# Two attention loops of an audio tower: the maxima are subtracted ahead of the transposes, and one exponential covers four heads

## The chip, the core and the metric

The kernel runs on one core of a Trainium2 chip. TensorE multiplies matrices and turns tiles, VectorE, ScalarE and GpSimd work element by element, SyncE starts DMAs, and GpSimd starts the indirect ones. Each engine takes its instructions in order and waits on semaphores. The metric is the device time of one execution in microseconds, lower is better; the median of several runs counts.

## The reference, cut to what matters

Input x is (16, 256, 256) in float32. Two layers follow each other. Layer 0 mixes pairs of tokens by a convolution, takes a layer norm, attends causally in a window of 64 keys, and runs a mixture of 16 experts (two per token) beside a shared one. Layer 1 attends causally within chunks of 128 tokens and runs 64 experts, three per token. Both attentions have 16 heads of 16 columns. What the change touches is, for each head:

```python
scores = jnp.where(valid, q @ k.T / 4, -inf)      # 128 queries x 128 keys, one item of the batch
attn = softmax(scores, axis=-1)
out = attn @ v
out = out.transpose(0, 2, 1, 3).reshape(B, S, D) @ Wo.T
```

## The kernel before, in words

**Tiling.** A batch item has 128 tokens, one per partition. The loops of layer 0 and layer 1 (`pairs(L0)`, `pairs(L1)`) go over `PAIRS` = 8 pairs of items, with t = 0, 1 inside a pair. `skewed_loop` (L82) runs a body for i = 0 to 9, in which a step for pair i+2, i+1, i, i-1 or i-2 is done when there is such a pair. Each engine has its own body with its own written order, and semaphores that count tie them; a wait holds all that stands behind it on its engine. Between the two loops stand shared MLP groups and the 16 experts (L1017 to L1071), behind the second the 64 experts (L1105 to L1134). None of that is touched.

**Banks.** PSUM has eight banks: four hold scores (`score_bank`, four heads each), one the mixed values (`mix_bank`), two the tokens and projections (`front_bank`), and one, `back_bank`, all of the rest in turn. The order on it is written in `back_order`. A job on it waits (`back_job`) until each earlier one was freed.

**One t of a pair.** `scores` (L839) fills four banks. On VectorE `greatest` (L1459) adds the mask to four heads of a bank, writes them to `probs` and keeps the negated maximum of each row. On ScalarE `exponentials` (L1204) takes four exponentials of 128x128 with the maximum as bias and the row's sum as a second output. TensorE turns the four (`turn_probs`, L847) into the same bank, ScalarE copies the bank to `probsT` (`keep_turned`, L1213), and `values` (L862) multiplies with v in strips of 32 columns. The next scores need all four banks copied. VectorE takes the reciprocal of the sums (`invert`, L1468), TensorE turns it (`turn_inverse`, L876) and spreads it over each head's rows (`spread_inverse`, L884), and VectorE's `normalise` (L1475) multiplies. `project_out` (L894), `residual` (L1481), layer norm (`residual_stats`, `expert_input`) follow.

**Routing.** `turn_ffn_in` (L903) and `route` (L911) give the logits, `choose` (from L1503) picks experts in a chain of small operations on VectorE, `weigh` and `count` (L921) follow, `place` (L1566 to L1581) works out the slots, and GpSimd's `scatter` (L669) writes the rows with four (layer 1: six) indirect DMAs a pair. `expert_input` of a pair waits until the scatter of the pair before has landed, as both use `ffn_in`. GpSimd also does `ln_scale` (L649, L651: the power for a layer norm), in layer 0 `affine` (L658, L661) and `add_input` (L677).

**Order before, per body i.** TensorE: scores(i,0), values(i-1,1), spread(i-1), count(i-2), V(i), turns 0,0, project_out(i-1), turns 0,1, turn_x(i+2), turns 0,2 and 0,3, scores(i,1), values(i,0), turn_normed(i+1), conv(i+2,0), turns 1,0, turn_ffn_in(i-1), Q(i+1), route(i-1), turns 1,1, K(i+1), turns 1,2, conv(i+2,1), turns 1,3, turn_inverse(i). VectorE: four `greatest` of t=0, front_b(i+1), normalise(i-1), place(i-2), front_c(i+1), residual(i-1), front_d(i+1), statistics(i-1), invert(i,0), four `greatest` of t=1, expert_input(i-1), mix_tokens, choose(i-1), weigh(i-1), invert(i,1), mix_tokens, token_stats(i+2). Steps for i+2, front_b and conv are layer 0's alone.

## Time and profile before

| | us |
|---|---|
| median of three runs | 1392.87 (1391.71 to 1394.64) |
| profiled execution | 1382.1 |
| its span, first to last instruction | 1380.2 |
| PE busy | 1166.3 (85%), 7488 instructions |
| ACT busy | 536.5 (39%), 1928 instructions |
| DVE busy | 482.9 (35%), 2616 instructions |
| POOL busy | 323.0 (23%), 319 instructions |

The profile comes from one execution on the chip. PE is TensorE's matmul stream, PEld its weight loads, DVE VectorE, ACT ScalarE, POOL GpSimd. A line number is that of the kernel above. The granted clock is a share of 2.4 GHz. Attention of layer 0 lies between about 65 and 308 us, that of layer 1 between 590 and 870.

### The profile page before, as it was taken

The page shows a single profiled execution, that of the slowest core. Times are in us where ns is not written, and L with a number is a line of the kernel's source. Part 1 is how long each engine was busy: PE and PEld are TensorE (multiplying, and loading weights), DVE is VectorE, ACT ScalarE, POOL GpSimd, SP SyncE. Part 2 cuts the span into 40 slices and gives each one's busy share as a digit, 9 for nine tenths or more (in the row PEclk, how much of TensorE's full clock was granted, in tenths as well). Part 3 has the DMA queues.
Part 4 walks back from the last instruction along what each step waited for, and adds up shares of the span by engine and source line. Part 5 has one row for each costly group of instructions (what it writes and reads, how often), then busy time and mean ns, then how long its engine had stood idle before and what let it go on. Part 6 is the DMA issues. An engine that isn't in the chain of part 4 may idle for free.

```text
span 1380.2 us, 24855 instructions
## 1 busy us (share of the span) xinstructions
PE 1166.3 (85%) x7488; PEld 948.1 (69%) x7488; DVE 482.9 (35%) x2616; ACT 536.5 (39%) x1928; POOL 323.0 (23%) x319
## 2 busy tenths in 40 slices
PE   6288888759899999868777773799999999999995
PEld 5176676535566666446555552799999999999995
DVE  3256776531122223225656553112121212121211
ACT  1287777721111111167767670222222222323231
POOL 2113334221123333200233212112121212112221
PEclk9699999859999999989888885799999999999998
DMA  9900000000465663360000002499999999999993
GB/s 325 341 24 32 31 31 28 17 12 30 139 143 121 145 146 77 80 244 1 23 23 13 8 8 67 144 317 299 319 296 319 297 316 300 316 299 316 300 296 77
DMA packets 148821, 218.09 MB, mean 158 GB/s; under 512 B 9604, under 2 KB 117094, under 8 KB 148737
## 3 DMA queue, kind: packets, MB, share of 16 engines
q1 hardware_dynamic: 129824, 197.18, 42.1%
q0 software_dynamic: 18944, 20.28, 8.8%
q8 instruction: 25, 0.41, 0.1%
q14 instruction: 28, 0.22, 0.0%
HBM read 178.51 MB, written 45.19 MB: 162 GB/s over the span
## 4 chain that ended last, share of the span: by engine, by line
PE 62%; DVE 10%; ACT 8%; issue 7%; DMA 5%; SPq 4%; POOL 3%; POOLq 0%; DVEq 0%; ACTq 0%
PE bank L1119 17%; PE bank L1132 16%; PE bank L1060 5%; ACT probs L1204 4%; DVE probs L1459 4%; PE bank L1071 3%; PE bank L1017 3%; PE bank L839 3%; SPq L519 2%; PE bank L815 2%; PE bank L1134 2%; POOL rows L669 2%; ACT probsT L1213 2%; PE bank L847 2%; PE bank L1027 2%
## 5 line engine op out<-in xcount | busy, mean ns | idle before, releaser
L1357 ACT ACTIVATE dhidT<-bank,b1T 128x128 f32<-128x128 f32 x512 | 145.9, 368 | 335.8 <-PE bank L1119 335.8
L1119 PE MATMUL bank<-probsT,arena 128*128 128x128 f32 x2048 | 241.3, 276 | 0.0
L1119 PEld LDWEIGHTS bank<-probsT,arena 128*128 128x128 f32 x2048 | 235.9, 193 | 0.5 <-DVE probsT L1743 0.4
L1132 PE MATMUL bank<-arena,dhidT 128*128 128x256 f32 x1024 | 231.6, 379 | 0.0
L1204 ACT ACTIVATE probs<-probs,neg_max 128x128 f32<-128x128 f32 x512 | 198.1, 391 | 75.1 <-DVE neg_max L1459 75.1
L1132 PEld LDWEIGHTS bank<-arena,dhidT 128*128 128x128 f32 x1024 | 189.8, 190 | 23.2
L741 POOL DMA_INDIRECT stream<-probsT,slot_token x64 | 98.6, 1540 | 403.1 <-DMA stream<-probsT,slot_token 352.7
L1764 DVE TENSOR_SCALAR probsT<-bank,slot_gate 128x256 f32<-128x256 f32 x64 | 30.9, 483 | 384.8 <-PE bank L1134 384.8
L1459 DVE CUSTOM_DVE_ANT_0 probs<-bank,mask 128x128 f32<-128x128 f32 x512 | 111.2, 286 | 97.7 <-PE bank L839 97.7
L847 PE MATMUL bank<-ident,probs 128*128 128x128 f32 x512 | 85.5, 295 | 40.4 <-ACT probs L1204 40.0
L712 POOL DMA_INDIRECT stream<-arena,slot_token x48 | 72.5, 1511 | 175.0 <-DVE arena L1714 163.1
L669 POOL DMA_INDIRECT rows<-ffn_in,scatter_i x80 | 79.6, 995 | 136.2 <-DVE scatter_i L1581 113.8
L1060 PE MATMUL bank<-rowsT,arena 128*128 128x320 f32 (+1 forms) x384 | 109.3, 442 | 0.0
L847 PEld LDWEIGHTS bank<-ident,probs 128*128 128x128 f32 x512 | 64.7, 152 | 59.1 <-ACT probs L1204 52.8
L1213 ACT ACTIVATE probsT<-bank 128x512 f32<-128x512 f32 x128 | 74.4, 589 | 65.2 <-PE bank L847 64.8
L1204 ACT ACTIVATION_READ_ACCUMULATOR probs<-probs,neg_max 128x1 f32 x512 | 97.6, 191 | 0.0
L1060 PEld LDWEIGHTS bank<-rowsT,arena 128*128 128x128 f32 (+1 forms) x384 | 69.2, 183 | 33.0 <-issue 1.6
L1333 ACT ACTIVATE arena<-bank 128x320 f32<-128x320 f32 (+1 forms) x48 | 20.9, 436 | 165.2 <-PE bank L1060 165.2
L649 POOL TENSOR_SCALAR var_eps<-moments 128x2 f32<-128x2 f32 x40 | 9.2, 230 | 275.8 <-DVE moments L1405 275.6
L1071 PE MATMUL bank<-arena 128*128 128x256 f32 (+3 forms) x288 | 67.3, 382 | 0.8 <-DVE arena L1714 0.8
L839 PE MATMUL bank<-kT,qT 32*128 32x256 f32 x512 | 46.0, 478 | 19.9 <-ACT probsT L1213 17.5
L1071 PEld LDWEIGHTS bank<-arena 128*128 128x128 f32 (+3 forms) x288 | 48.2, 172 | 18.6 <-issue 5.4
(163 smaller groups left out, 1433.1 us busy)
## 6 DMA issues: line engine op xcount, KB each, us to landing
arena<-L_ffn_w SPq DMA_DIRECT2D x128, 1024.0 KB, 6.9
rows<-zeros SPq DMA_DIRECT2D x13, 1024.0 KB, 13.1
drows<-rows SPq DMA_DIRECT2D x64, 132.0 KB, 7.8
arena<-L_ffn_w_gate SPq DMA_DIRECT2D x16, 352.0 KB, 3.7
arena<-L_ffn_w_up SPq DMA_DIRECT2D x16, 352.0 KB, 4.4
early<-rows SPq DMA_DIRECT2D x16, 264.0 KB, 2.7
early<-x SPq DMA_DIRECT2D x8, 512.0 KB, 3.6
arena<-L_ffn_w_down SPq DMA_DIRECT2D x16, 256.0 KB, 3.2
```

The costliest lines, as they stand in the source:

```text
L669: g.indirect_dma_start(L.rows, bass.IndirectOffsetOnAxis(ap=scatter_i[:, k, t:t + 1], axis=0), ffn_in[:, t, :], None, bounds_check=L.E * L ...
L741: g.indirect_dma_start(stream, bass.IndirectOffsetOnAxis(ap=slot_token[:, u, 0:1], axis=0), dy[:, u % 2, :], None, bounds_check=N + NCT * ...
L839: last = pe.matmul(score_bank[b][:, 2 * m * P:2 * (m + 1) * P], qT[row:row + 32, m, t, :], kT[row:row + 32, m, t, :, :], start=True, stop= ...
L847: last = pe.transpose(score_bank[b][:, j * P:(j + 1) * P], probs[:, t, head(b, j), :], ident[:, :])
L1060: mm = pe.matmul(dst[0:m, 0:C0], w[:, c, f:f + m], rowsT[:, c, :], start=c == 0, stop=c == DC - 1)
L1071: mm = pe.matmul(bank[6 + (NCT * u + s) % 2][0:m, 0:D], hidT[u][0:fm, j, r:r + m], down_w[u][0:fm, j, :], start=j == 0, stop=j == NFT - 1)
L1119: mm = pe.matmul(bank[2 + 2 * (u % 2) + half][:, jj * P:(jj + 1) * P], w1_sb[u][:, c, j * P:(j + 1) * P], drowsT[:, u % 2, c, :], start=c ...
L1132: pe.matmul(bank[6 + u % 2][:, 0:D], dhidT[:, u % 2, j, :], w2_sb[u][:, j, :], start=j == 0, stop=False)
L1204: last = act.activation(probs[:, t, hd, :], probs[:, t, hd, :], ACT.Exp, scale=-1.0, bias=neg_max[:, t, hd:hd + 1], accum_out=exp_sum[:, t ...
L1213: act.activation(probsT[:, b, :], score_bank[b][:, :], ACT.Copy).then_inc(L.turned, 1)
L1357: last_ = act.activation(dhidT[:, u % 2, j, :], bank[2 + 2 * (u % 2) + half][:, jj * P:(jj + 1) * P], ACT.Gelu, bias=b1T[:, j, bass.ds(e, 1)])
L1459: last = dve.tensor_tensor_reduce(probs[:, t, hd, :], score_bank[b][:, j * P:(j + 1) * P], L.mask[:, :], -1.0, 3e38, ALU.add, ALU.min, neg ...
```

## The change

The maxima are no longer subtracted inside the exponential. For banks 0 and 2 GpSimd writes (negated maximum) - (negated score) for four heads in one operation; for banks 1 and 3 ScalarE does it with four `Identity` activations. TensorE turns these differences. One `Exp` activation per bank then replaces the copy of the turned scores to `probsT`. As the exponentials give no row sums any longer, `add_up` makes them: sixteen matmuls of `probsT` with `pick` (ones in the column of a head) in strips of 32 columns, once per t, on the back bank. `invert` takes the reciprocal of that 128x128 result straight from the bank, which replaces the turn and the copy of the reciprocals; `spread` has 128 rows in place of 16. The heads lie in `probs` by bank.

The bodies are put in another order. `turn_ffn_in`, `route`, `choose` and what hangs on them work on pair i-2 in place of i-1. `invert(i-1,1)` comes behind the first four `greatest`, `invert(i,0)` behind the second four. `project_out(i-1)`, `residual` and `expert_input(i-1)` move to the second half. On GpSimd the subtractions of t=1 come ahead of `scatter(i-2)` and `ln_scale(1, i-1)`, and `ln_scale(2, i+1)` and `add_input(i-2)` to the front. ScalarE's order becomes: less_greatest(0,1), keep_ffn_inT(i-2), less_greatest(0,3), keep_v, exponentials(0,0) and (0,1), the token copies, exponentials(0,2) and (0,3), keep_spread(i-1), less_greatest(1,1), keep_normedT(i+1), less_greatest(1,3), exponentials(1,0) and (1,1), keep_q, exponentials(1,2), keep_k, exponentials(1,3). The diff, cut to its core:

```diff
--- before.py
+++ after.py
-            order = [(0, INVERSE)]
-            for i in range(1, PAIRS + 2):
-                for p, k in ((i - 1, SPREAD), (i - 2, COUNT), (i - 1, OUT), (i - 1, TURN_FFN), (i - 1, ROUTE), (i, INVERSE)):
+            order = []
+            for i in range(PAIRS + 2):
+                for p, k in ((i - 1, SUM1), (i - 2, TURN_FFN), (i - 2, ROUTE), (i - 1, SPREAD), (i - 2, COUNT), (i, SUM0), (i - 1, OUT)):
                     if 0 <= p < PAIRS:
                         order += [(p, k)]
             return {job: n for n, job in enumerate(order)}
@@ -660,6 +657,13 @@
+            def less_greatest(L, i, t, b):
+
+                wait(pool, L.max_done, 8 * i + 4 * t + b + 1)
+                settle(pool, i)
+                g.tensor_tensor(probs[:, t, b, :, :], over(neg_max[:, t, b, :], 2, [P, HEADS_PER_BANK, P]), probs[:, t, b, :, :],
+                                ALU.subtract).then_inc(L.less_pool, 1)
+
...
             ln_scale(L0, 0, 0)
-            ln_scale(L0, 2, 1)
 
             def phase_a(i):
-                before_, next_, ahead = there(i - 1, PAIRS), there(i + 1, PAIRS), there(i + 2, PAIRS)
+                now, before_, next_ = there(i, PAIRS), there(i - 1, PAIRS), there(i + 1, PAIRS)
+                if now:
+                    less_greatest(L0, i, 0, 0)
+                    less_greatest(L0, i, 0, 2)
+                if next_:
+                    ln_scale(L0, 2, i + 1)
+                if there(i - 2, PAIRS):
+                    add_input(i - 2)
                 if next_:
                     affine(i + 1, False)
                     ln_scale(L0, 0, i + 1)
+                if now:
+                    less_greatest(L0, i, 1, 0)
+                    less_greatest(L0, i, 1, 2)
                 if there(i - 2, PAIRS):
                     scatter(L0, i - 2)
                 if before_:
                     ln_scale(L0, 1, i - 1)
-                    add_input(i - 1)
-                if ahead:
-                    ln_scale(L0, 2, i + 2)
                 if isinstance(i, int) and i == 1:
...
 
             def phase_c(i):
-                if there(i + 1, PAIRS):
+                now, before_, next_ = there(i, PAIRS), there(i - 1, PAIRS), there(i + 1, PAIRS)
+                if now:
+                    less_greatest(L1, i, 0, 0)
+                    less_greatest(L1, i, 0, 2)
+                if next_:
                     ln_scale(L1, 0, i + 1)
+                if now:
+                    less_greatest(L1, i, 1, 0)
+                    less_greatest(L1, i, 1, 2)
                 if there(i - 2, PAIRS):
                     scatter(L1, i - 2)
-                if there(i - 1, PAIRS):
+                if before_:
@@ -842,9 +859,9 @@
 
             def turn_probs(L, i, t, b):
 
-                wait(pe, L.exp_done, 8 * i + 4 * t + b + 1)
+                wait(pe, L.less_act if b % 2 else L.less_pool, 4 * i + 2 * t + b // 2 + 1)
                 for j in range(HEADS_PER_BANK):
-                    last = pe.transpose(score_bank[b][:, j * P:(j + 1) * P], probs[:, t, head(b, j), :], ident[:, :])
+                    last = pe.transpose(score_bank[b][:, j * P:(j + 1) * P], probs[:, t, b, j, :], ident[:, :])
                 last.then_inc(L.turn_full, 1)
 
             def values(L, i, t):
                 wait(pe, L.back_free, back(L, i, k))
 
-            def turn_inverse(L, i):
-
-                wait(pe, L.inv_done, 2 * i + 2)
-                back_job(L, i, INVERSE)
-                for t in range(2):
-                    last = pe.transpose(back_bank[0:HEADS, t * P:(t + 1) * P], exp_inv[:, t, :], ident[:, :])
+            def add_up(L, i, t):
+
+                if isinstance(i, int) and i == 0:
+                    pe.wait_ge(pick_ready, 3)
+                wait(pe, L.turned, 8 * i + 4 * t + SBANKS)
+                back_job(L, i, SUM0 + t)
+                for j in range(HEADS_PER_BANK):
+                    for b in range(SBANKS):
+                        last = pe.matmul(back_bank[b * STRIP:(b + 1) * STRIP, 0:P], pick[:, j, :], probsT[:, b, j * P:(j + 1) * P],
+                                         start=j == 0, stop=j == HEADS_PER_BANK - 1, skip_group_check=True)
                 last.then_inc(L.back_full, 1)
 
             def spread_inverse(L, i):
 
-                wait(pe, L.back_free, back(L, i, INVERSE) + 1)
+                wait(pe, L.back_free, back(L, i, SUM1) + 1)
                 back_job(L, i, SPREAD)
                 for m in range(DC):
-                    last = pe.matmul(back_bank[:, m * D:(m + 1) * D], own_rows[:, m * P:(m + 1) * P], exp_invT[:, :],
+                    last = pe.matmul(back_bank[:, m * D:(m + 1) * D], spread[:, m, :],
@@ -930,50 +952,53 @@
                         pe.wait_ge(router_in, 16 * ROUTER_LOADS)
 
                     ahead = L is L0 and there(i + 2, PAIRS)
+                    older = there(i - 2, PAIRS)
                     if now:
                         scores(L, i, 0)
                     if before_:
+                        add_up(L, i - 1, 1)
                         values(L, i - 1, 1)
-                        spread_inverse(L, i - 1)
-                    if there(i - 2, PAIRS):
-                        count(L, i - 2)
+                    if older:
+                        turn_ffn_in(L, i - 2)
                     if now:
                         project_v(L, i)
                         turn_probs(L, i, 0, 0)
-                    if before_:
-                        project_out(L, i - 1)
-                    if now:
                         turn_probs(L, i, 0, 1)
+                    if older:
+                        route(L, i - 2)
                     if ahead:
                         turn_x(i + 2)
                     if now:
                         turn_probs(L, i, 0, 2)
                         turn_probs(L, i, 0, 3)
+                    if before_:
+                        spread_inverse(L, i - 1)
+                    if ahead:
+                        conv(i + 2, 0)
+                    if older:
+                        count(L, i - 2)
+                    if now:
                         scores(L, i, 1)
+                        add_up(L, i, 0)
                         values(L, i, 0)
                     if next_:
                         turn_normed(L, i + 1)
-                    if ahead:
-                        conv(i + 2, 0)
                     if now:
                         turn_probs(L, i, 1, 0)
                     if before_:
-                        turn_ffn_in(L, i - 1)
-                    if next_:
-                        project_qk(L, i + 1, 0)
-                    if before_:
-                        route(L, i - 1)
+                        project_out(L, i - 1)
                     if now:
                         turn_probs(L, i, 1, 1)
                     if next_:
+                        project_qk(L, i + 1, 0)
+                    if now:
+                        turn_probs(L, i, 1, 2)
+                    if next_:
                         project_qk(L, i + 1, 1)
                     if now:
-                        turn_probs(L, i, 1, 2)
+                        turn_probs(L, i, 1, 3)
                     if ahead:
                         conv(i + 2, 1)
-                    if now:
-                        turn_probs(L, i, 1, 3)
-                        turn_inverse(L, i)
 
                 if L is L0:
@@ -1194,31 +1220,23 @@
                 act.activation(v_pad[:, :, :].rearrange("p g (s a d) -> p (g s) a d", a=4, d=HD)[:, :, 0:4:3, :],
                                bk[:, :].rearrange("p (g r d) -> p g r d", r=2, d=HD), ACT.Copy).then_inc(free, 1)
 
-            def exponentials(L, i, t, b):
-                if b == 0:
-
-                    wait(act, L.inv_done, 2 * i + t - 1)
+            def less_greatest(L, i, t, b):
+
                 wait(act, L.max_done, 8 * i + 4 * t + b + 1)
                 for j in range(HEADS_PER_BANK):
-                    hd = head(b, j)
-                    last = act.activation(probs[:, t, hd, :], probs[:, t, hd, :], ACT.Exp, scale=-1.0,
-                                          bias=neg_max[:, t, hd:hd + 1], accum_out=exp_sum[:, t, hd:hd + 1])
-                last.then_inc(L.exp_done, 1)
-
-            def keep_turned(L, i, t, b):
-                n = 8 * i + 4 * t + b
-
-                wait(act, L.turn_full, n + 1)
+                    last = act.activation(probs[:, t, b, j, :], probs[:, t, b, j, :], ACT.Identity, scale=-1.0,
+                                          bias=neg_max[:, t, b, j:j + 1])
+                last.then_inc(L.less_act, 1)
+
+            def exponentials(L, i, t, b):
+
+                wait(act, L.turn_full, 8 * i + 4 * t + b + 1)
                 wait(act, L.pv_done, 2 * i + t)
-                act.activation(probsT[:, b, :], score_bank[b][:, :], ACT.Copy).then_inc(L.turned, 1)
+                act.activation(probsT[:, b, :], score_bank[b][:, :], ACT.Exp).then_inc(L.turned, 1)
 
...
+            dve.memset(pick[:, :, :], 0.0).then_inc(pick_ready, 1)
+            dve.wait_ge(pick_ready, 1)
+            for j in range(HEADS_PER_BANK):
+                last = dve.memset(pick[:, j, j:STRIP:HEADS_PER_BANK], 1.0)
+            last.then_inc(pick_ready, 1)
+            for m in range(DC):
+                own = ident[:, :].rearrange("p (b n) -> p b n", b=SBANKS)[:, :, 2 * m:2 * m + 2]
+                last = dve.tensor_copy(spread[:, m, :].rearrange("p (b r d) -> p b r d", b=SBANKS, r=2),
+                                       over(own, 3, [P, SBANKS, 2, HD]))
+            last.then_inc(pick_ready, 1)
...
@@ -1455,17 +1480,15 @@
                 wait(dve, L.score_full, 2 * i + t + 1)
                 settle(dve, i)
                 for j in range(HEADS_PER_BANK):
-                    hd = head(b, j)
-                    last = dve.tensor_tensor_reduce(probs[:, t, hd, :], score_bank[b][:, j * P:(j + 1) * P],
+                    last = dve.tensor_tensor_reduce(probs[:, t, b, j, :], score_bank[b][:, j * P:(j + 1) * P],
                                                     L.mask[:, :], -1.0, 3e38, ALU.add, ALU.min,
-                                                    neg_max[:, t, hd:hd + 1])
+                                                    neg_max[:, t, b, j:j + 1])
                 last.then_inc(L.max_done, 1)
 
             def invert(L, i, t):
-                wait(dve, L.exp_done, 8 * i + 4 * t + 4)
-
-                wait(dve, L.back_full, back(L, i - 1, INVERSE) + 1)
-                dve.reciprocal(exp_inv[:, t, :], exp_sum[:, t, :]).then_inc(L.inv_done, 1)
+                assert not isinstance(i, int) or back(L, i, SUM0 + t) > back(L, i - 1, SPREAD)
+                wait(dve, L.back_full, back(L, i, SUM0 + t) + 1)
+                dve.reciprocal(inverse[:, t, :], back_bank[:, 0:P]).then_inc(L.back_free, 1)
 
             def normalise(L, i):
 
@@ -1602,45 +1625,43 @@
                 def body(i):
                     now, before_, next_ = there(i, PAIRS), there(i - 1, PAIRS), there(i + 1, PAIRS)
                     ahead = L is L0 and there(i + 2, PAIRS)
+                    older = there(i - 2, PAIRS)
                     if now:
-                        greatest(L, i, 0, 0)
-                    if there(i - 2, PAIRS) and L is L1:
-                        less_greatest(i - 2)
-                    if now:
-                        for b in range(1, SBANKS):
+                        for b in range(SBANKS):
                             greatest(L, i, 0, b)
+                    if before_:
+                        invert(L, i - 1, 1)
                     if next_ and L is L0:
                         front_b(i + 1)
                     if next_ and L is L1:
                         front_c(L1, i + 1)
+                    if older:
+                        choose(L, i - 2)
+                        if L is L0:
+                            weigh(L0, i - 2)
+                        else:
+                            less_greatest(i - 2)
+                    if next_ and L is L0:
+                        front_c(L0, i + 1)
                     if before_:
                         normalise(L, i - 1)
-                    if there(i - 2, PAIRS):
+                    if older:
                         if L is L1:
                             weigh(L1, i - 2)
                         place(L, i - 2)
-                    if next_ and L is L0:
-                        front_c(L0, i + 1)
+                    if next_:
+                        front_d(L, i + 1)
+                    if now:
+                        for b in range(SBANKS):
+                            greatest(L, i, 1, b)
+                    if ahead:
+                        mix_tokens(i + 2, 0)
+                    if now:
+                        invert(L, i, 0)
                     if before_:
                         residual(L, i - 1)
-                    if next_:
-                        front_d(L, i + 1)
-                    if before_:
                         residual_stats(L, i - 1)
-                    if now:
-                        invert(L, i, 0)
-                        for b in range(SBANKS):
-                            greatest(L, i, 1, b)
-                    if before_:
                         expert_input(L, i - 1)
-                    if ahead:
-                        mix_tokens(i + 2, 0)
-                    if before_:
-                        choose(L, i - 1)
-                        if L is L0:
-                            weigh(L0, i - 1)
-                    if now:
-                        invert(L, i, 1)
                     if ahead:
                         mix_tokens(i + 2, 1)
                         token_stats(i + 2)

```

## Rows read from the trace of the kernel before

**Rows 1.** Windows, a pair each: length, PE, PEld, DVE, ACT, POOL, clock, DMA.

```profile
138.61:167.90 29.29, 24.74 (x210) 20.10 (x211) 20.66 (x124) 22.34 (x86) 10.62 (x13) 0.94 0.10 36
708.69:739.50 30.81, 24.11 (x186) 18.34 (x186) 17.94 (x113) 20.82 (x82) 7.83 (x10) 0.83 0.03 11
```

**Rows 2.** Groups in that pair, loop 0: busy us, mean ns, idle before.

```profile
L1204 ACT ACTIVATE probs<-probs,neg_max 128x128 f32<-128x128 f32 x32 | 12.4, 393 | 3.2 <-DVE neg_max L1459 3.2
...
L1204 ACT ACTIVATION_READ_ACCUMULATOR probs<-probs,neg_max 128x1 f32 x32 | 6.1, 192 | 0.0
...
L1213 ACT ACTIVATE probsT<-bank 128x512 f32<-128x512 f32 x8 | 4.7, 590 | 3.6 <-PE bank L847 3.6
```

**Rows 3.** Timeline of TensorE, loop 0: start, duration (us), line, operation, [idle before].

```profile
143.32 3.41 PE L823 MATMUL bank<-wT,normedT 128*128 128x256 f32 x8
...
153.23 1.15 PE L839 MATMUL bank<-kT,qT 32*128 32x256 f32 x16 [0.69 <-ACT probsT L1213]
154.31 1.08 PE L862 MATMUL bank<-probsT,v_pad 128*32 128x128 f32 x32
155.32 0.66 PE L804 MATMUL bank<-ident,normed 128*128 128x128 f32 x4
...
158.80 0.65 PE L903 MATMUL bank<-ident,ffn_in 128*128 128x128 f32 x4 [0.66 <-DVE ffn_in L1412]
159.29 1.89 PE L815 MATMUL bank<-normedT,wT 128*128 128x256 f32 x8
161.02 0.96 PE L911 MATMUL bank<-router,ffn_inT 128*128 128x16 f32 x8
```

**Rows 4.** Timeline of GpSimd in the same pair.

```profile
144.24 1.27 POOL L658 TENSOR_TENSOR early<-early,gamma 128x512 f32<-128x512 f32 x1 [3.84 <-DVE early L1412]
145.77 1.27 POOL L661 TENSOR_TENSOR h<-early,beta 128x512 f32 x1 [0.26 <-POOL early L658]
```

**Rows 5.** Timeline of VectorE, the two forms of reciprocal.

```profile
152.20 0.25 DVE L1468 RECIPROCAL exp_inv<-exp_sum 128x16 f32<-128x16 f32 x1
...
163.47 0.17 DVE L1511 RECIPROCAL rsmall<-rsmall 128x2 f32<-128x2 f32 x1
```

**Rows 6.** Timeline of VectorE, steps of both loops.

```profile
144.07 0.69 DVE L1475 TENSOR_TENSOR mixedT<-bank,inv_rows 128x512 f32<-128x512 f32 x1
...
145.95 1.12 DVE L1572 TENSOR_SCALAR validf<-posf 128x4 f32<-128x4 f32 x1
...
149.24 0.69 DVE L1481 TENSOR_TENSOR h<-h,bank 128x512 f32 x1
...
154.55 0.29 DVE L1459 CUSTOM_DVE_ANT_0 probs<-bank,mask 128x128 f32<-128x128 f32 x1 [2.10 <-PE bank L839]
...
157.94 0.73 DVE L1412 TENSOR_SCALAR ffn_in<-h,moments,rstd 128x256 f32 x2
...
162.02 0.19 DVE L1503 TENSOR_TENSOR logits<-bank,rb 128x32 f32<-128x32 f32 x1 [3.02 <-PE bank L911]
...
166.46 0.16 DVE L1557 TENSOR_TENSOR weight<-top_v,rsmall 128x4 f32<-128x4 f32 x1
...
290.92 0.17 DVE L1572 TENSOR_SCALAR validf<-posf 128x4 f32<-128x4 f32 x1
...
703.95 0.29 DVE L1503 TENSOR_TENSOR logits<-bank,rb 128x128 f32<-128x128 f32 x1 [5.07 <-PE bank L911]
...
707.23 0.19 DVE L1535 TENSOR_TENSOR running<-earlier,chosen 128x64 bf16<-128x64 bf16 x1
...
715.87 0.29 DVE L1566 COPY count_sb<-bank 128x128 f32<-128x128 f32 x1
...
718.54 0.16 DVE L1581 TENSOR_TENSOR scatter_i<-slotf,tmpf 128x6 int32<-128x6 f32 x1
```

**Rows 7.** Timeline of GpSimd, loop 1: first scatter issue, last rstd.

```profile
719.58 1.07 POOL L669 DMA_INDIRECT rows<-ffn_in,scatter_i  x1 [3.83 <-DVE scatter_i L1581]
...
727.39 0.72 POOL L651 TENSOR_TENSOR rstd<-var_eps,half_neg 128x2 f32<-128x2 f32 x1
```

111 lines of the change are left out of this document (52 added, 59 removed).

## The prediction

> **What bounds the kernel now.** I read the slices of the span first, then the table by stretches, then the timelines of single pairs on each engine. The change touches only the two attention loops, about 65 to 308 us and 590 to 870 us. Everything between and behind them is left as it is. Loop 0 takes 29.29 us for a pair in the middle, loop 1 30.81 us [rows 1]. In such a pair no engine is full: TensorE is busy 24.74 us at a mean granted clock of 0.94 (24.11 at 0.83 in loop 1), ScalarE 22.34, VectorE 20.66, GpSimd 10.62 [rows 1]. So a pair is paced by chains of hand-overs between queues that each keep one order. ScalarE's largest part is the exponentials: 32 of 393 ns and as many accumulator reads of 192 ns. They follow each other about 0.385 us apart, some 12.3 us a pair, and the eight copies of transposed scores add 8 x 0.59, with 3.6 us idle before them [rows 2]. TensorE waits for them in places; that is the part the change relieves. The other thing to see is TensorE's clock: eight matmul records of 128x256 take 1.89 us at 2.4 GHz and 3.41 us at 1.2 GHz, and the slow ones stand behind a pause of TensorE [rows 3].
>
> **The change part by part.**
>
> ScalarE. Removed per pair: 12.3 us of exponentials, and the copy of the reciprocals. Added: 16 plain activations of 128x128 for half the banks. No row shows that form; an exponential with its read repeats after 0.385 us, so 16 cost at most 6.2 us, and without the read (spans 393 against 192) perhaps 4.2. The eight copies become eight exponentials of the same 128x512 shape; I keep 0.59 us, because both are one activation over the same bank [rows 2]. ScalarE falls from 22.3 to about 15 us and leaves every long chain.
>
> GpSimd. Added: four 128x512 subtractions a pair. The product with gamma has that shape, two operands and a broadcast, and takes 1.27 us [rows 4], so 5.1 us a pair; GpSimd goes to 15.7 us in loop 0, far from full. Its order matters more: the two subtractions of t=1 now stand ahead of `scatter` of pair i-2, with its four (six) DMA issues, and ahead of `ln_scale(1, i-1)`. Both therefore wait for the second set of maxima.
>
> TensorE. Added: 32 small matmuls a pair in column strips, in the shape of `values`, whose 32 records take 1.08 us and of which the next group starts 1.01 behind [rows 3]: 2 x 1.01. The turn of the reciprocals goes (under half a microsecond), the spreading matmuls keep their columns. Net about +1.7 us of work, 26.5 us in a pair of loop 0.
>
> VectorE. The reciprocal of 128x16 takes 0.25 us and one of 128x2 0.17 us [rows 5]: 14 columns cost 0.087 us, 6.2 ns a column. The new one has 128 columns, so 0.17 + 126 x 6.2 ns = 0.95 us, twice a pair. The lower end is the 0.29 us of a 128x128 pass such as a maximum's [rows 6]; I take 0.95, since it comes from the same operation. The Trainium skill (VectorE: DVE Perf Modes, First, the fixed hardware budget) says that the reciprocal divides iteratively "with a repeat count of 8"; that speaks for a price by column of this size, and no row shows 128 columns. By an estimate of eight repeats at that page's clock of 0.96 GHz it would be about 1.2 us instead, and each loop some 0.3 to 0.5 us a pair longer.
>
> The order on VectorE and TensorE is the part that decides. In before, `choose` of pair i-1 stands at the end of a body, filled in while TensorE has Q, K and transposes to do. After it, `choose` of pair i-2, `front_c`, `normalise`, `place` and `front_d` all stand between the two sets of maxima. `choose` needs `route(i-2)`. That needs `turn_ffn_in(i-2)`, which is behind `add_up(i-1,1)` on the one back bank, so it waits until `invert(i-1,1)` has freed it. And `invert` waits behind sixteen maxima. Follow this ring for loop 0:
> - scores to first maximum: 153.23 to 154.55, 1.32 [rows 3, 6]; sixteen maxima, 154.55 to 157.94, 3.39 [rows 6]; reciprocal 0.95;
> - TensorE: turn of the expert input 0.49 (158.80 to 159.29), V 1.73 (159.29 to 161.02), two banks of transposes 2 x 0.49, router 0.96 [rows 3]: 4.16;
> - `choose` and `weigh`, 162.02 to 166.62: 4.60; `normalise`, `place` and a pair of statistics, 144.07 to 149.24: 5.17, of which about 0.95 is a small operation held up beside GpSimd (below); `front_d` 0.73 [rows 6];
> - sixteen maxima 3.39, one `mix_tokens` and the reciprocal: 4.7. TensorE sits before `project_out`, because the back bank is only freed by `invert(i,0)` behind these maxima;
> - TensorE: `project_out`, Q, K and a convolution 4 x 1.73, with three banks of transposes 3 x 0.49: 8.39, and then the next scores.
>
> The sum is 1.32 + 3.39 + 0.95 + 4.16 + 4.60 + 5.17 + 0.73 + 4.7 + 8.39 = 33.4 us. TensorE now pauses longer, ahead of the expert input, of `turn_normed` and of `project_out`; a slow stretch costs 3.41 - 1.89 = 1.5 us [rows 3]. One lies in before's 29.29. With one on the ring I get 34.4 when half a microsecond is taken off for hand-overs that overlap. That is +5.1 us over 29.29 for six pairs: +31.
>
> Loop 1's ring goes through GpSimd, since `expert_input(i-1)` needs the scatter of i-2 landed and `ln_scale(1, i-1)` done. It runs: three sets of maxima before bank 2 is ready 2.64, subtraction 1.27, hand-over 0.3; first scatter issue to the rstd, 719.58 to 728.11, 8.53 [rows 7]; expert input 0.73, maxima 3.39, reciprocal 0.95, TensorE as above 4.2; `choose` 703.95 to 707.42, 3.5; `normalise` and `weigh` 1.2, `place` 715.87 to 718.70, 2.83, `front_d` 0.73 [rows 6, 7]. That is 30.3; with hand-overs 0.7 and a slow stretch 1.5, 32.5 against 30.81: +1.7 for seven pairs, +12. Behind the last pair of loop 1, TensorE, VectorE and GpSimd run one after the other. There the sum, its reciprocal, and the expert input, router and `choose` of pair 6 are new ahead of the last scatter, partly beside other waits: +5. The first two pairs have no router stage, and ScalarE's relief counts there: -3 together. Total 31 + 12 + 5 - 3 = +45 us. The new constants are made on VectorE before the loads of the first microseconds have landed, so at no cost; without that cover they would be about 1 us.
>
> The profiled execution took 1382.1 us (span 1380.2), which is 10.8 below the median 1392.87. So +45 is 1427 for that execution and 1438 for the median.
>
> **A contention that could add.** GpSimd's product ran 144.24 to 145.51 and its addition 145.77 to 147.04. A comparison of four columns on VectorE that began at 145.95 took 1.12 us where its like takes 0.17; `normalise`, which reads PSUM and one SBUF tile, took its usual 0.69 beside the product, and the product its usual 1.27 [rows 4, 6]. So small operations with all operands in SBUF are held until GpSimd is through, and maxima (PSUM and mask) should not be. [...]
>
> **The rivals.**
> 1. Faster: TensorE's work paces the pairs. What speaks for it is ScalarE's fall by 7 us and that TensorE's waits in before are mostly for ScalarE. Its place is the second half of a body. If `choose` and `place` fit beside other work after all, a pair takes TensorE's 26.5 us plus 1 of gaps, 27.5 in both loops: -1.8 x 7 and -3.3 x 7, -36, 1357. It decides once VectorE's stretch from router result to `front_d` is under about 6 us; the rows give 10.5. Against it: VectorE's queue is strict here. 0.10.
> 2. The rings are as described but the reciprocal is a 0.29 us pass: four or five tenths to 1.3 us less a pair in each, and less idling: about +22, 1415. 0.15, still slower.
> 3. Maxima are held beside the subtractions: two of 1.27 us per pair on the ring, more than 16 x 2.5 = +40 on top, 1478. 0.07.
> 4. The change doesn't do what it says, with the relief and the longer ring cancelling within 3 us: 0.04.
>
> **How the numbers follow.** The forecast of 1438 has 0.64 (with slow stretches from none to three a pair, 1422 to 1462), the short reciprocal 0.15, contention 0.07, faster 0.10, no change 0.04. A difference of 0.2% is about the least that can be told from none here. So slower 0.86, same 0.04, faster 0.10. The range leaves out the faster case, no change and most of contention: 1402 to 1470.
>
> **What would show it.** Right: pairs of 33 to 36 us in loop 0 and 32 to 34 in loop 1; ScalarE at half its share; the 128x128 reciprocal near 0.95 us; TensorE idle before the turn of the expert input, released by the reciprocal; the second maxima beginning only behind `place` and `front_d`; in loop 1 `ffn_in` waiting for scatter or rstd. Wrong: pairs below 29 us; second scores and maxima starting as early in a pair as before; a reciprocal of 0.3 us; or maxima longer than 0.29 us beside GpSimd.

## The result, and the profile after

The changed kernel takes 1428.89 us, the median of four runs (1425.01 to 1429.12). The kernel before took 1392.29 beside it. The ratio is 1.0269, with a 95% interval of 1.0244 to 1.0294. The forecast was slower, 1438.0, with a range of 1402 to 1470.

The profiled execution took 1428.66 us, with a span of 1426.9. The table splits the span of four executions, two of each kernel, by events of TensorE's timeline: the first turn of tokens behind the load, the first product of the shared MLP, the first scores of loop 1, and the first turn of the dense rows. Before the first event lie about 65 us in each.

| us | loop 0 | between the loops | loop 1 | rest | span |
|---|---|---|---|---|---|
| before | 243.6 | 287.3 | 275.4 | 509.1 | 1380.2 |
| before, second execution | 245.7 | 293.2 | 275.2 | 508.3 | 1387.6 |
| after | 276.7 | 298.4 | 279.5 | 507.8 | 1426.9 |
| after, second execution | 278.8 | 288.2 | 288.5 | 509.4 | 1431.5 |

So the time is lost in loop 0, 33 us in both pairs of executions, and in loop 1, 4 to 13 us. The stage between the loops has nothing of the change in it. It differs between executions of the same kernel by 6 and 10 us, so a difference of that size between two single executions is not put down to an edit.

One pair of each loop, in the view by windows (length, PE, PEld, DVE, ACT, POOL, clock, DMA), to be held against [rows 1]:

```profile
217.93:255.24 37.31, 28.90 (x273) 24.10 (x272) 21.74 (x123) 15.01 (x35) 14.69 (x17) 0.86 0.04 14
747.72:778.48 30.76, 21.81 (x248) 17.82 (x249) 19.30 (x113) 13.35 (x32) 11.98 (x14) 0.94 0.03 11
```

ScalarE fell to 15.0 us a pair as reckoned, and the pair is 8 us longer. No engine is full. The waits of the whole span say what is late (engine, what waited and its line, for whom: us in total, times, longest):

```profile
PE bank L925 <- DVE inverse L1491: 37.8, 14, 3.7
PE bank L916 <- DVE inverse L1491: 23.8, 14, 2.1
PE bank L943 <- DVE running L1558: 23.7, 12, 3.6
...
DVE ffn_in L1437 <- DMA rows<-ffn_in,scatter_i: 36.1, 9, 7.7
```

TensorE waits 61.6 us for the two inversions, before the turn of the expert input (L925) and before `project_out` (L916). In the kernel before, where the reciprocals were 128x16 [rows 5], its waits for them were 6.6 us in all:

```profile
PE bank L876 <- DVE exp_inv L1468: 6.6, 12, 1.4
```

The ring of loop 0, first on TensorE and then on VectorE (start, duration, [idle before and its releaser]):

```profile
217.93 1.15 PE L856 MATMUL bank<-kT,qT 32*128 32x256 f32 x16
...
224.60 0.65 PE L925 MATMUL bank<-ident,ffn_in 128*128 128x128 f32 x4 [3.63 <-DVE inverse L1491]
225.09 2.76 PE L840 MATMUL bank<-wT,normedT 128*128 128x256 f32 x8
227.65 1.88 PE L864 MATMUL bank<-ident,probs 128*128 128x128 f32 x8
...
234.73 1.15 PE L856 MATMUL bank<-kT,qT 32*128 32x256 f32 x16
236.88 1.08 PE L896 MATMUL bank<-probsT,pick 128*32 128x128 f32 x32 [1.00 <-DVE count_sb L1589]
...
243.91 3.78 PE L916 MATMUL bank<-wT,mixedT 128*128 128x256 f32 x8 [1.89 <-DVE inverse L1491]
...
248.34 2.64 PE L832 MATMUL bank<-normedT,wT 128*128 128x256 f32 x8
...
255.24 1.13 PE L856 MATMUL bank<-kT,qT 32*128 32x256 f32 x13
```

```profile
218.57 0.75 DVE L1425 BATCH_NORM_STATS2 stats<-early 128x6 f32<-128x256 f32 x2
...
220.21 0.29 DVE L1483 CUSTOM_DVE_ANT_0 probs<-bank,mask 128x128 f32<-128x128 f32 x1 [0.53 <-issue]
...
223.59 0.95 DVE L1491 RECIPROCAL inverse<-bank 128x128 f32<-128x128 f32 x1
225.02 1.68 DVE L1437 TENSOR_SCALAR early<-early,moments,rstd 128x256 f32<-128x256 f32 x2 [0.48 <-POOL rstd L648]
...
230.37 0.19 DVE L1526 TENSOR_TENSOR logits<-bank,rb 128x32 f32<-128x32 f32 x1 [3.67 <-PE bank L933]
...
234.95 0.75 DVE L1425 BATCH_NORM_STATS2 stats<-h 128x6 f32 x2 [0.27 <-DVE weight L1580]
...
238.55 0.74 DVE L1437 TENSOR_SCALAR normed<-h,moments,rstd 128x256 f32 x2
239.20 0.28 DVE L1483 CUSTOM_DVE_ANT_0 probs<-bank,mask 128x128 f32<-128x128 f32 x1
...
242.91 0.94 DVE L1491 RECIPROCAL inverse<-bank 128x128 f32<-128x128 f32 x1
```

Scores go out at 234.73, but their maxima begin at 239.20, behind `front_c`, `normalise`, `place` and `front_d`. The new reciprocal is a 0.95 us operation, 32 times. GpSimd's subtraction takes 1.04 us (64 of them), and the maxima beside it keep their 0.29. In loop 1 it is GpSimd's queue that shows (two timelines, GpSimd's and VectorE's):

```profile
768.69 1.04 POOL L664 TENSOR_TENSOR probs<-neg_max,probs 128x512 f32<-128x512 f32 x1 [0.65 <-DVE neg_max L1483]
769.89 1.07 POOL L673 DMA_INDIRECT rows<-ffn_in,scatter_i  x1 [0.17 <-issue]
...
776.38 0.97 POOL L673 DMA_INDIRECT rows<-ffn_in,scatter_i  x1 [0.30 <-issue]
```

```profile
778.71 0.41 DVE L1437 TENSOR_SCALAR ffn_in<-h,moments,rstd 128x256 f32 x1 [4.35 <-DMA rows<-ffn_in,scatter_i]
```

The scatter's indices were ready at 765.4 (`scatter_i`, 765.22 and 0.15 long), but its first issue is at 769.89, behind two subtractions. The last lands 2.3 us behind its issue at 776.38, and `expert_input` has waited 4.35 us for it. Its rstd, which stands behind the same six issues, was ready only 0.3 us earlier, at 778.42.

A second chain ends at nearly the same time. At the head of this pair `expert_input` was through at 748.70, and still the maxima had to wait 0.34 us for the scores. Those had waited for the last exponentials, which stand behind `project_out` and so behind the inversion (TensorE, then VectorE):

```profile
747.72 1.15 PE L856 MATMUL bank<-kT,qT 32*128 32x256 f32 x16 [1.41 <-ACT probsT L1235]
```

```profile
749.04 0.29 DVE L1483 CUSTOM_DVE_ANT_0 probs<-bank,mask 128x128 f32<-128x128 f32 x1 [0.34 <-PE bank L856]
```

### The profile page after: what moved, and what is told of

Same layout as the page of the kernel before. It is cut to its first block, busy times and chain, and to the rows that moved or that the text cites. A ratio compares the mean times of both kernels' runs of the same rounds, so it can differ in the third digit from the quotient of the medians.

```text
span 1426.9 us, 26130 instructions
## 1 busy us (share of the span) xinstructions
PE 1182.6 (83%) x8480; PEld 975.9 (68%) x8480; DVE 504.4 (35%) x2623; ACT 416.6 (29%) x1144; POOL 388.1 (27%) x380
## 4 chain that ended last, share of the span: by engine, by line
PE 63%; DVE 17%; issue 6%; DMA 5%; SPq 3%; POOL 2%; ACT 2%; DVEq 0%; POOLq 0%; ACTq 0%
PE bank L1145 16%; PE bank L1158 15%; DVE probs L1483 6%; PE bank L1086 5%; PE bank L832 4%; PE bank L1043 3%; PE bank L1097 3%; PE bank L916 3%; SPq L521 2%; PE bank L864 2%; PE bank L1160 2%; PE bank L840 2%; DVE inverse L1491 2%; DMA early<-rows 2%; PE bank L1053 2%
## 5 line engine op out<-in xcount | busy, mean ns | idle before, releaser
L664 POOL TENSOR_TENSOR probs<-neg_max,probs 128x512 f32<-128x512 f32 x64 | 66.5, 1040 | 272.1 <-DVE neg_max L1483 272.1
L1227 ACT ACTIVATE probs<-probs,neg_max 128x128 f32<-128x128 f32 x256 | 81.6, 390 | 153.8 <-DVE neg_max L1483 153.8
L1086 PE MATMUL bank<-rowsT,arena 128*128 128x320 f32 (+1 forms) x384 | 118.3, 469 | 0.0
L1086 PEld LDWEIGHTS bank<-rowsT,arena 128*128 128x128 f32 (+1 forms) x384 | 74.2, 196 | 37.1 <-issue 8.2
L864 PE MATMUL bank<-ident,probs 128*128 128x128 f32 x512 | 80.9, 297 | 17.1 <-POOL probs L664 15.7
L864 PEld LDWEIGHTS bank<-ident,probs 128*128 128x128 f32 x512 | 68.0, 156 | 30.5 <-POOL probs L664 19.8
L1726 DVE TENSOR_TENSOR arena<-arena,bank 128x320 f32<-128x320 f32 (+1 forms) x48 | 23.3, 486 | 116.7 <-ACT arena L1348 116.7
L925 PE MATMUL bank<-ident,ffn_in 128*128 128x128 f32 x64 | 11.2, 302 | 53.8 <-DVE inverse L1491 37.8
```

What stands on the lines that cost most here:

```text
L864: last = pe.transpose(score_bank[b][:, j * P:(j + 1) * P], probs[:, t, b, j, :], ident[:, :])
L1086: mm = pe.matmul(dst[0:m, 0:C0], w[:, c, f:f + m], rowsT[:, c, :], start=c == 0, stop=c == DC - 1)
L1227: last = act.activation(probs[:, t, b, j, :], probs[:, t, b, j, :], ACT.Identity, scale=-1.0, bias=neg_max[:, t, b, j:j + 1])
```

## The experiments

Theory: the ring of the prediction. The new order puts `choose` to `front_d` between the two sets of maxima, and both inversions behind sixteen maxima each. Rivals: the new arithmetic itself is what costs (its reciprocal above all); or GpSimd's part of it (its queue, or its hold on VectorE). All ratios are to the kernel before, run beside.

**d: the new order with the old arithmetic.** The exponentials on ScalarE with sums, 128x16 reciprocals and `own_rows` are put back; the steps keep the order of after on every queue, as far as the old arithmetic has them. ScalarE's exponentials and copies alternate, and the inversions need the back bank no longer, so `invert(i,0)` stands ahead of the second maxima and `invert(i,1)` behind `expert_input`. The cut shows tiles and the order on the bank.

```diff
-        spread = sb("spread", [P, DC, P])
-        inverse = sb("inverse", [P, 2, P])
+        exp_sum = sb("exp_sum", [P, 2, HEADS])
+        exp_inv = sb("exp_inv", [P, 2, HEADS])
+        own_rows = sb("own_rows", [HEADS, D])
...
-                for p, k in ((i - 1, SUM1), (i - 2, TURN_FFN), (i - 2, ROUTE), (i - 1, SPREAD), (i - 2, COUNT), (i, SUM0), (i - 1, OUT)):
+                for p, k in ((i - 2, TURN_FFN), (i - 2, ROUTE), (i - 1, SPREAD), (i - 2, COUNT), (i - 1, OUT), (i, INVERSE)):
```

> The kernel before in its arithmetic (exponentials with sums on ScalarE, copies of the turned scores, turned reciprocals, no sums on TensorE, no subtractions on GpSimd), but with the new order of the bodies: router, choose, weigh of pair i-2 between the sets of maxima, project_out and expert_input in the second half. Order theory: choose, normalise, place and front_d now stand ahead of the second maxima and ScalarE's long exponentials come behind them; 25 to 45 us above before, 1417 to 1437. Work theory: the order costs little, within 10 us of before's 1392.

Measured: 1432.35, ratio 1.0311 (1.0279 to 1.0344). Loop 0 took 268.5 us and loop 1 293.9, 25 and 19 above before. But the link that is late is another one than in after. The first row is of before, the second of d:

```profile
PE bank L847 <- ACT probs L1204: 40.0, 36, 1.9
```

```profile
PE bank L851 <- ACT probs L1212: 89.4, 84, 2.3
```

TensorE waits 49 us more for exponentials. The reading is that the second maxima come late in the body, and that sixteen exponentials stand behind them, which at the prediction's 0.385 us each take 6 us. It is argued from the waits and the order, and not tested by itself. So the order costs 41 us under the old arithmetic, within the 25 to 45 that the theory gave. The new arithmetic takes the exponentials' link away and puts the inversions' in its place. The median of after is 3.5 us lower than d's, which the intervals of the two ratios do not tell apart.

**g and h: the new arithmetic in the old order.** `choose(i-1)` is again at the end of a body, the counts are copied at its head, inversions come behind eight maxima. `spread_inverse` and `project_out` had to move behind the first transposes, since they now need the sum of i-1, and GpSimd's second subtractions stand behind `scatter`. h is g with those second subtractions on ScalarE. The cut shows the order on the back bank.

```diff
-                for p, k in ((i - 1, SUM1), (i - 2, TURN_FFN), (i - 2, ROUTE), (i - 1, SPREAD), (i - 2, COUNT), (i, SUM0), (i - 1, OUT)):
+                for p, k in ((i - 2, COUNT), (i - 1, SUM1), (i - 1, SPREAD), (i - 1, OUT), (i, SUM0), (i - 1, TURN_FFN), (i - 1, ROUTE)):
```

> The change's arithmetic in (nearly) the order of before: choose of pair i-1 again at the end of a body, turn_ffn_in and route of i-1 between the second transposes, count copied at the head of a body; inversions behind two banks of maxima as in b, spread_inverse behind the first transposes and project_out ahead of the second scores, since both now need the inversion of i-1; GpSimd's second subtractions behind scatter. If the order is what costs and the arithmetic is worth what after (1428.9) stands below d (1432.4) plus what b gained over after (28), this takes about 1360, 25 to 40 us below before. If the inversion's own ring (scores, maxima, reciprocal, spread, copy, normalise, project_out inside one body) costs what ScalarE's relief gives, it takes 1385 to 1400. Above 1410 would say that the arithmetic, and not the order, is the larger cost.

> g with the subtractions of t=1 all on ScalarE. In g GpSimd's second subtractions stand behind the scatter's six issues of 1.28 us (7.7 us) in loop 1, so there the transposes of t=1 wait: if that is so, loop 1 is 2 to 4 us a pair shorter here than in g, 15 to 30 us in all, as between b and c (33). If the scatter is through before the second maxima are, the two are within 3 us.

Measured: g 1416.30, ratio 1.0169 (1.0111 to 1.0226); h 1399.54, ratio 1.0080 (1.0050 to 1.0110). The forecast of 1360 for g was wrong by 56 us. Its trace has these waits:

```profile
PE bank L864 <- POOL probs L662: 56.0, 15, 7.7
...
PE bank L916 <- DVE mixedT L1499: 18.4, 16, 1.6
PE bank L896 <- DVE h L1505: 18.1, 12, 2.5
```

The first is GpSimd's second subtraction, queued behind six scatter issues; with it gone (h) loop 1 falls from 296.2 to 285.2 us. The other two are the ring that the arithmetic itself makes: sum, inversion, spread, copy, `normalise`, `project_out` and `residual` of pair i-1 all inside half a body, and the next sum waits for the bank. In before the reciprocals came with the exponentials' sums, ahead of all this. That these two waits are what costs is argued and not tested. In h they are as long as in g, but the longest wait there is for the expert input, which itself waits for the scatter of the pair before (before, then h):

```profile
PE bank L903 <- DVE ffn_in L1412: 28.2, 15, 10.3
```

```profile
PE bank L922 <- DVE ffn_in L1437: 61.6, 14, 11.3
```

So in this order, as I wrote it, the change of arithmetic costs more than it relieves, 11 us even in h (0.0080 of 1390), and by which link stays open. g's own expectation said that above 1410 the arithmetic would be the larger cost. h takes 17 us of that back, which belonged to a queue order of g alone. "Only the order costs" falls all the same: neither half of the change pays by itself, and the two halves don't add (41 and 11 against 37 together).

**a: the reciprocal as a plain copy.** The rows of the result are then not normalised.

```diff
-                dve.reciprocal(inverse[:, t, :], back_bank[:, 0:P]).then_inc(L.back_free, 1)
+                dve.tensor_copy(inverse[:, t, :], back_bank[:, 0:P]).then_inc(L.back_free, 1)
```

> The changed kernel (median 1428.9 us), with a plain copy in place of the reciprocal of the 128x128 sums, so the normalisation is left out of what is computed. The reciprocal takes 0.95 us in the trace, a copy of 128x128 from a bank 0.29. Order theory (the new order makes a ring through the two inversions, the router stage and the second maxima): both lie on the ring of loop 0 and one on that of loop 1, so 0.66 x 2 x 6 + 0.66 x 7 = 13 us less, up to 25 where a shorter pause of TensorE also keeps its clock at 2.4 GHz: 1404 to 1416, still above before's 1392. Work theory (the price is the added work of reciprocals, sums and subtractions): more than half of the 36 us goes, under 1410, since the reciprocal is the longest added step.

Measured: 1408.98, ratio 1.0137 (1.0105 to 1.0169), 20 us below after.

```profile
235.64 0.28 DVE L1491 COPY inverse<-bank 128x128 f32<-128x128 f32 x1
```

The operation is 0.67 us shorter. Two a pair for the six pairs of loop 0 that have a router stage are 8.0 us, and that loop took 267.9, which is 8.8 and 10.9 below after's two executions. That fits both inversions lying wholly on the ring there, though executions of one kernel differ by 2 us in this loop. Loop 1 took 276.0 against 279.5 and 288.5. The median lies in the 1404 to 1416 of the order theory and also under the 1410 of the work theory, so this run does not choose between them; b does. The rival of a short reciprocal had 1415.

**b, f and c: two edits, one by one and together.** b puts each inversion behind eight maxima instead of sixteen. f lets ScalarE do all subtractions of t=1, so that no subtraction waits for the second maxima ahead of the scatter on GpSimd. c has both.

```diff
--- b
+                        for b in range(2):
+                            greatest(L, i, 1, b)
+                        invert(L, i, 0)
+                        for b in range(2, SBANKS):
                             greatest(L, i, 1, b)
-                        invert(L, i, 0)
--- f, GpSimd
-                    less_greatest(L1, i, 1, 0)
-                    less_greatest(L1, i, 1, 2)
--- f, ScalarE
+                        less_greatest(L, i, 1, 0)
...
+                        less_greatest(L, i, 1, 2)
```

> The changed kernel with both inversions put behind the second of the four banks of maxima in place of the fourth; nothing is added or left out. Order theory: the back bank comes free 1.7 us earlier at both places, TensorE's pauses before the turn of the expert input (3.63 us in loop 0, 2.69 in loop 1) and before project_out (1.90 and 1.57) shrink by about that, 3.3 us a pair for six pairs of loop 0 and 1.7 to 3 for seven of loop 1: 30 to 40 less, 1389 to 1399. Work theory: VectorE has the same work in the same body, so the wait only moves to the maxima of banks 2 and 3 and their subtractions: within 8 us of 1428.9.

> The changed kernel with one edit: the subtractions of t=1 all on ScalarE, the inversions left where the change has them. It completes the square of after (1428.9), b (inversions early, 1401.1) and c (both, 1368.2). If the two edits add, the ScalarE half is worth what it was between b and c, -33, and this takes about 1396: loop 1 near 27.5 us a pair because the scatters no longer stand behind GpSimd's subtractions. If instead they pull on different links of one ring, the late inversions go on holding the back bank in both loops, so loop 0 stays near 34 to 36 us a pair and loop 1 falls by only 1 to 2 us: 1410 to 1422.

> As b, and the subtractions of t=1 all on ScalarE (16 activations more a pair in place of two GpSimd operations), so that GpSimd can start the scatter of pair i-2 at once. Order theory: in loop 1 expert_input waits 4.4 us for the landed scatter in the changed kernel; with the scatter started 4 us earlier that wait is gone and TensorE's pause of 1.4 us before the next scores too: 8 to 20 us below b, 1370 to 1390. Rival: the wait is hidden by TensorE's Q, K and transposes, and ScalarE's longer t=1 part (four subtractions of 1.28 us ahead of the first exponentials) takes its place: b's time or up to 10 above it.

| | inversions late | inversions early |
|---|---|---|
| GpSimd and ScalarE subtract t=1 | after 1428.89 | b 1401.14, 1.0074 (1.0045 to 1.0102) |
| ScalarE alone | f 1431.05, 1.0281 (1.0220 to 1.0342) | c 1368.19, 0.9848 (0.9821 to 0.9876) |

Here too the stages are those of one profiled execution each: f 278.1 us in loop 0 and 283.7 in loop 1; b 256.3 and 279.2; c 247.2 and 252.1. b adds and removes no work and is 28 us below after, 20 to 23 of them in loop 0. That is 2 us outside the order theory's 1389 to 1399 and 20 outside the work theory's 1421 to 1437. c is 2 us below its 1370 to 1390. The second edit gives nothing alone and 33 us on top of the first. f lies above what either theory gave it, the sum of the parts (1396) furthest: its pairs in loop 1 are 30.8 or 34.0 us long, as after's are. There are two rings of nearly one length in loop 1, and the traces show each. In b VectorE's queue stands at `expert_input`, which waits for a scatter that was issued behind two subtractions, and the next maxima and the inversion come late behind it:

```profile
748.16 0.74 DVE L1437 TENSOR_SCALAR ffn_in<-h,moments,rstd 128x256 f32 x2 [6.88 <-DMA rows<-ffn_in,scatter_i]
```

In f the first scatter goes out 4.85 us behind the second scores (761.04 to 765.89; 761.38 to 769.89, 8.51, in after), but `project_out` waits for the inversion and then runs at the lower clock. `expert_input` now waits for its rstd, which needs `project_out`. But the link that ends last is TensorE's: the next scores go out at 779.76, behind `project_out`, Q, K and the transposes, 2.1 us after `expert_input` is through, and the maxima wait 3.43 us for them:

```profile
769.97 3.62 PE L913 MATMUL bank<-w_out,mixedT 128*128 128x256 f32 x8 [1.44 <-DVE inverse L1490]
...
779.76 0.50 PE L850 MATMUL bank<-kT,qT 32*128 32x256 f32 x4 [1.41 <-ACT probsT L1232]
```

```profile
776.92 0.74 DVE L1436 TENSOR_SCALAR ffn_in<-h,moments,rstd 128x256 f32 x2 [1.28 <-POOL rstd L648]
```

With both links cut, the windows of c (loop 0, loop 1) are:

```profile
201.13:232.03 30.90, 26.02 (x274) 21.64 (x273) 23.00 (x123) 16.83 (x43) 12.64 (x15) 0.94 0.05 18
726.67:754.16 27.49, 20.02 (x249) 16.74 (x249) 19.25 (x113) 15.43 (x40) 9.92 (x12) 1.00 0.03 10
```

c is faster than before, by 23 us at the medians, all of it in loop 1; its loop 0 is still 3.6 and 1.5 us longer than before's two executions. TensorE's waits for inversions fell from 61.6 to 17.5 us. From b's profiled execution to c's the pairs of loop 1 lose 17 us, its tail 10 and loop 0 9, half of those behind the first scores of its last pair. The two rings speak for the 17; no run follows the rest.

**k, l and n: what is left in c.** k moves `add_input(i-2)` behind GpSimd's `ln_scale(0, i+1)`. l copies the counts right behind the router's weights. n gives ScalarE the subtractions of t=0 as well.

```diff
--- k, GpSimd
-                if there(i - 2, PAIRS):
-                    add_input(i - 2)
                 if next_:
                     affine(i + 1, False)
                     ln_scale(L0, 0, i + 1)
+                if there(i - 2, PAIRS):
+                    add_input(i - 2)
--- l, VectorE
                         else:
                             less_greatest(i - 2)
+                        keep_count(L, i - 2)
--- n, GpSimd
-                    less_greatest(L1, i, 0, 0)
-                    less_greatest(L1, i, 0, 2)
--- n, ScalarE
+                        less_greatest(L, i, 0, 0)
...
+                        less_greatest(L, i, 0, 2)
```

> c_invert_early_less_act with GpSimd's addition of the expert input for pair i-2 moved behind its product for pair i+1 in loop 0. In c's trace front_d's scaling and two operations of choose on VectorE (1.68, 1.04 and 0.80 us instead of 0.73, 0.17 and 0.17) lie beside these GpSimd operations and are on the ring. If that holding costs the ring, a pair of loop 0 loses 1 to 2.5 us: 1354 to 1363 against c's 1368. If GpSimd's order only moves the overlap to other small operations, or if TensorE has become the pace of loop 0, within 3 us of c.

> c_invert_early_less_act with the copy of the counts from the back bank made right behind the last step of the weights on VectorE, ahead of front_c. In c's trace the column sums of t=0 wait 1.41 us for this copy in loop 0. If TensorE's back bank is on the ring there, loop 0 loses about 1.4 us a pair and loop 1 some 0.4: 1356 to 1361. If the ring runs over VectorE, front_c and with it the scores of the next pair come later by the wait for the counts, and the time is that of c or a few us more: 1367 to 1374.

> c_invert_early_less_act (1368.2) with the subtractions of t=0 on ScalarE too, so that GpSimd subtracts nothing. ScalarE gets two more groups of four activations of 1.28 us a pair, ahead of keep_ffn_inT and keep_v. If GpSimd's half of t=0 is off the ring, and ScalarE (454 us busy of 1361) has room, the time is within 4 us of c. If ScalarE's copies of ffn_inT and of the inversions spread over the rows are late behind the longer row of subtractions, 0.5 to 1.3 us a pair is added: 1375 to 1386.

Measured: k 1368.15, ratio 0.9815 (0.9756 to 0.9874); l 1373.73, 0.9847 (0.9768 to 0.9927); n 1365.98, 0.9805 (0.9768 to 0.9841). None can be told from c (0.9848, 0.9821 to 0.9876). So k and l came out as their second alternatives, without the gains hoped for, and n as its first. In k the hold is moved and not removed, as the groups of VectorE in loop 0 show (busy us, mean ns), first c and then k:

```profile
L1436 DVE TENSOR_SCALAR early<-early,moments,rstd 128x256 f32<-128x256 f32 x12 | 9.1, 800 | 8.0 <-POOL rstd L648 8.0
L1530 DVE TENSOR_TENSOR shifted<-logits,rsmall 128x32 f32<-128x32 f32 x7 | 5.6, 800 | 0.2
...
L1594 DVE TENSOR_SCALAR validf<-posf 128x4 f32<-128x4 f32 x7 | 1.2, 170 | 0.2
```

```profile
L1594 DVE TENSOR_SCALAR validf<-posf 128x4 f32<-128x4 f32 x7 | 5.6, 801 | 0.2
L1436 DVE TENSOR_SCALAR early<-early,moments,rstd 128x256 f32<-128x256 f32 x12 | 4.4, 409 | 8.0 <-POOL rstd L648 8.0
L1530 DVE TENSOR_TENSOR shifted<-logits,rsmall 128x32 f32<-128x32 f32 x7 | 2.7, 386 | 0.2
```

Of 7.6 us won on two groups 4.4 are lost on `validf`, and loop 0 is 248.4 against 247.2. In l the sums of t=0 no longer wait for the counts, but `turn_normed` waits 1.25 us for `front_d`, and loop 0 takes 246.0. n says that GpSimd's share of the subtractions for t=0 bought nothing: with it gone too the time is that of c or 2 us less.

**after and before once more.**

> The changed kernel itself, unchanged, to see which part of its stages differs from one profiled execution to the next. In the first profile the stage of the untouched experts between the loops took 298.4 us (five groups of 24 products at 8.35 us instead of 6.66) where before took 287.3 (one such group). If that follows from the change, it is 296 to 300 again. If it is chance of the clock, 287 to 293, and the span is some 8 us shorter; loop 0 stays at 34 to 37 us a pair and loop 1 near 31 either way.

> The kernel before itself, to see in which stage its executions differ: the profiled one took 1382.1 us, 10.8 below the median. If the loops vary by the clock granted behind each pause, loop 0 is 245 to 255 us here instead of 243.6 and the span is 1385 to 1395. If they don't, the stages agree within 2 us and the span is again near 1380.

Measured: 1433.22 and 1389.58, one execution each; the stages stand in the table of the result. The stage between the loops has 16 groups of 24 products. In after's first profile five took 8.42 us, one 8.96 and ten 6.73. In its second two were above 6.73 (8.29 and 8.42), in before's first one (8.42) and in before's second three (8.79, 8.91, 8.42). That stage's excess was chance. In loop 1 the second execution has pairs of 34 us where the first, with one exception, has 30.8; near 31 was expected of both:

```profile
753.60 2.74 PE L840 MATMUL bank<-w_qkv,normedT 128*128 128x256 f32 x8
...
771.67 3.61 PE L916 MATMUL bank<-w_out,mixedT 128*128 128x256 f32 x8 [1.56 <-DVE inverse L1491]
```

The same steps behind the same pauses took 1.89 and 1.99 us in the first execution. So the length of a pair with two pauses on its ring is known only within 3.3 us, by the clock that is granted behind them.

## Why the prediction was right, and where it was off

The forecast ring is there, link by link (the pair from 217.93; each span between two starts of the rows above):

| step | predicted | measured |
|---|---|---|
| scores to first maximum | 1.32 | 2.28 |
| sixteen maxima | 3.39 | 3.38 |
| reciprocal | 0.95 | 1.01 |
| TensorE to the logits | 4.16 | 5.77 |
| `choose`, `weigh` | 4.60 | 4.58 |
| statistics, `normalise`, `place` | 5.17 | 3.60 |
| `front_d` | 0.73 | 0.65 |
| maxima, a token bank, reciprocal | 4.7 | 4.71 |
| TensorE to the next scores | 8.39 | 11.33 |
| sum | 33.4, taken as 34.4 | 37.31 |

- Right: the places of both inversions, the price of the reciprocal (0.95 us, and not the 1.2 of the other estimate), `choose` to `front_d` ahead of the second maxima, and that ScalarE's relief of 7 us buys nothing in this order. From the first scores of pair 1 to those of pair 7 loop 0 is 32.3 us longer; +31 was forecast for its six pairs with a router stage, before the gain of the first pairs.
- Mis-sized by 3 us a pair: the slow stretches. I allowed one of 1.5 us [rows 3]. This pair has 4.5 us of them (V 2.76 and transposes 1.88, 5.77 - 4.16 = 1.6; `project_out` 3.78, a turn 1.06, Q 2.64, 11.33 - 8.39 = 2.9). That the total agreed is because other pairs had 31.3 and 34.7 us (the five with a router stage 35.5 in the mean, where 34.4 was forecast), and the first 27.5 (+1.1, where I had a gain).
- Missed, 1 us: statistics of the tokens stand ahead of the maxima on VectorE. Too dear, 1.6 us: nothing was held in `place` here; the hold had moved to `front_b` (1.68), behind the reciprocal and off the ring.
- Loop 1: +14 us was forecast (12 + 5 - 3), +4 and +13 were measured. The ring through the scatter is there and sums as forecast, 30.3 against 30.76. The two allowances on it (0.7 and 1.5) were absent in one execution, whose 30.8 lies below the 32 to 34 named as the sign, and pairs were 3.3 us longer in the other. The first two pairs gained 6.4, the tail cost 3.9 (+5 was forecast). The step missed is that a second ring of the same length runs through the inversion, `project_out` and the next scores. In after's own trace the maxima wait 0.34 us for it, and b and f show that either ring holds the pair alone.
- GpSimd's subtraction 1.04 us for 1.27, ScalarE's four activations take 1.28 us, so sixteen 5.1, within the 4.2 to 6.2.
- The rivals: maxima are not held (0.29 us beside subtractions); the reciprocal is not short; TensorE doesn't pace the pairs in after. In c's loop 1 a pair takes 27.5 us, the length that the faster rival named, but it took an edit on two rings to get there.
- Luck: the spans differ by 46.7 us where +45 was forecast, but 11.1 of that lie between the loops, where nothing changed. The two loops together are 37.2 us longer in the first pair of executions and 46.4 in the second.
- Off: the step from the profiled execution to the median. The medians differ by 36.6 us. I added before's 10.8 us to both. Its second execution is 7.4 us above the first, 5.9 of it between the loops, so the 10.8 was chance of one execution and not an offset of all. The forecast of 1438 was too high by that.

What stays open: an order that suits the new arithmetic in loop 0. c is 3.6 us longer there than before's first execution and n 0.9 us shorter, with 2.1 us between before's own two, and nearly all their gain is in loop 1. Open as well is how much of h's 11 us is the arithmetic's own, and where c's gain outside the pairs comes from.

## What to carry to other kernels

When a step leaves a busy engine, look at the order that it needs: here the arithmetic relieved ScalarE by 7 us a pair, and its sums and reciprocals went onto a bank that seven jobs share in strict order. Follow the ring through every queue and put the operation that frees a shared bank as early as its inputs allow; moving two lines was worth 28 us. If an edit gives nothing, try it together with its neighbour before dropping it: the scatter's release was worth nothing alone and 33 us once the other ring of the same length was cut.

## What the runs showed of the hardware

- A reciprocal of 128x128 takes 0.95 us on VectorE where a copy of the same tile takes 0.28. One of two columns takes 0.17 [rows 5], so each further column costs 6.2 ns.
- A 128x256 scaling in SBUF (two of them 0.73 us) takes 1.68 us beside a GpSimd addition, so larger operations than the four-column one are held too. The Trainium skill (SBUF — State Buffer, SBUF: two separate sides) calls the port pair of VectorE and GpSimd an exclusive lock, kept for a whole instruction. The trace agrees: in before the held comparison ends at 147.07 and the addition beside it at 147.04 [rows 4, 6]. k moved the addition, and the hold moved with it, from 800 to 409 ns on one group and from 170 to 801 on another.
- Six indirect scatters follow each other 1.28 us apart on GpSimd's queue, 7.7 us in all, and in g TensorE waited up to 7.7 us for the subtraction behind them.
- The clock behind the same pause differs between executions: 1.89 or 2.74 us for the same eight products, 1.99 or 3.61.
